# The 128x128 mix of projected tokens: three products of rounded operands in place of one fp32 product

## The chip, the cores and the metric

The kernel runs on one core of one Trainium2 chip. The metric is the time of one execution on the device in microseconds (us), as the median of several runs. A profile is one execution recorded by the hardware profiler; its span goes from the first instruction to the last.

## The reference, cut to what matters

Thirty-two sequences of 128 tokens with 512 features pass four residual blocks. The change is in the product that joins the first two: attention pooling, and the down-projection of an adapter chosen by the sequence's id.

```
attn_in = tanh(hidden @ W1 + b1)                 # block 1
p       = softmax(masked scores)
x1      = x + (p @ x) / cnt
z       = relu(x1 @ Wd[profile] + bd)            # block 2
y       = x1 + z @ Wu[profile] + bu
x2      = x1 + layernorm(y) * g + b
...                                              # block 3: a reaction and diffusion stencil
h       = gelu(x3 @ W1 + b1)                     # block 4: 512 -> 2048 -> 384 shared + 128 of an expert
out     = x3 + concat(h @ W2 + b2, h @ We[index] + be)
```

With A = softmax / cnt + identity, x1 = A x. The kernel doesn't multiply x1 by Wd. It projects first, u = x Wd (128 tokens x 128), and then mixes the projected tokens, z^T = u^T A^T, which is one 128x128 by 128x128 product for each sequence.

## The kernel before, in words

Sequences go in 16 pairs, p = 0 to 15. `step(p)` runs block 4 of pair p in 16 slots t; each slot makes one 128-wide piece of the hidden layer for both sequences (256 columns). Blocks 1 to 3 of the next pair, s = p + 1 (the "front"), are spread over the same slots by the table `STEADY`. Its entries are pairs of slots, the first for sequence j = 0, the second for j = 1. Those of interest: `u` at 2 and 5 (projection), `pt` at 4 and 6 (the weights A are turned, that is transposed), `pool` at 5 and 7 (the mix, then the pooling product), `up` at 7 and 9.

An accurate product is made in one of two ways. A **plain fp32** product is one call on fp32 operands; the trace shows it as two records. A **split** product rounds each operand to the type fp32r (`hi`), takes the difference to the original, rounded too (`lo`), and adds three fp32r products, hi hi, hi lo and lo hi; each is one record. Block 4 (`mlp_in`, L1098, 256 columns; `mlp_out`, L1131 and L1136, 512 columns), the hidden layer of the attention (L1275), the pooling and the up-projection (`split_product`, L1192 to L1196, 512 columns) are split products in the loop. The projection (`project`, L1164, 128 columns), the scores (L1154) and the mix (`mix_projected`, L1175, 128 columns) are plain.

The order on TensorE in one slot is fixed by hand:

```
mlp_in(p, t)
front_piece(p, t)      # slot 5: mix and pooling of j = 0, then projection of j = 1
mlp_out(p, t - 1)      # slot 7: up-projection of j = 0, then mix and pooling of j = 1
```

Each engine runs its own list in order and meets the others at semaphores. Around the mix of sequence j before the change:

- TensorE projects u into PSUM (`u_of[0]`, in the tile `turn`). ScalarE copies it to `th` (`copy_u`, L602).
- TensorE turns `prob` (the weights A) into PSUM (`small`, L1170). ScalarE copies that back to `prob` as fp32 (`copy_weights`, L607) and rounds it to `side_hi` (`round_weights`, L611). VectorE makes `side_lo` from both (`split_side_lo`, L807); the pooling product needs these two.
- TensorE mixes `th` and `prob` into `zT_of[0]` (L1175), and runs the pooling product right after.

`th` and `prob` are reused in each pair. The loop over p = 1 to 14 makes the fronts of pairs 2 to 15, so 28 sequences; pairs 0 and 1 have their own code with plain products.

Of the kernel before, what the change touches and what calls it, by code (L numbers as in the profile page):

```python
# [5 lines left out]
F32 = mybir.dt.float32  # L6
# [63 lines left out]
def need(eng, sem, n):  # L70

    if isinstance(n, int) and n <= 0:
        return
    eng.wait_ge(sem, n)


def build(nc, x, xT, ids, kept_src, once_src, l0_w1, dw, uw, ub, lng, lnb,
          w1, w2, b2, we, be, out):
    with ExitStack() as ctx:
        def sb(name, shape, dt=F32):  # L80
            return ctx.enter_context(nc.sbuf_tensor(name, shape, dt))
# [4 lines left out]
        def sem(name):  # L86
            return ctx.enter_context(nc.semaphore(name))
# [2 lines left out]

        shapes = dict(w1=[P, DC, HID], w2e=[P, HC, W2C], l0_w1=[P, DC, P])
        with ExitStack() as loaded:
            w1_raw, w2e_raw, l0_w1_raw = (loaded.enter_context(nc.sbuf_tensor(f"{n}_raw", shape, F32))
                                                  for n, shape in shapes.items())
        w1_lo, w2e_lo, l0_w1_lo = (sb(f"{n}_lo", shape, F32R) for n, shape in shapes.items())
        w1_hi, w2e_hi, l0_w1_hi = (sb(f"{n}_hi", shapes[n], F32R) for n in ("w1", "w2e", "l0_w1"))
        xT_raw = sb("xT_raw", [P, DC * TOK])
        res = sb("res", [P, 2, D])  # L100
# [55 lines left out]
        rows_z, cols_z = (w1_raw[:, 0, (HC - 2 + i) * P:(HC - 1 + i) * P] for i in range(2))  # L156
        ones_row, ub_rows = w1_raw[0:1, 2, (HC - 2) * P:(HC - 1) * P], [xT_v[0:1, 2 * j:2 * j + 2, :] for j in range(2)]
        pens_next = w1_raw[:, 1, (HC - 2) * P:HC * P].rearrange("p (j n) -> p j n", j=2)
        th = sb("th", [P, TOK])
        prob = sb("prob", [P, 2, P])  # L160
        vrep = sb("vrep", [P, P])
        ident = sb("ident", [P, P])
        after = sb("after", [P, P], BF16)
# [41 lines left out]
        def th_of(j):  # L205
            return th[:, j * P:(j + 1) * P]

        def h_slot(t):
            return h_ps[t % 2][:, 0:TOK]

# [14 lines left out]
        hid_done, th_made, sc_done = sem("hid_done"), sem("th_made"), sem("sc_done")  # L225
        pen_made, ms_made, nmax_made = sem("pen_made"), sem("ms_made"), sem("nmax_made")
        exp_made, den_made, rden_made = sem("exp_made"), sem("den_made"), sem("rden_made")
        soft_made, pT_done, at_made = sem("soft_made"), sem("pT_done"), sem("at_made")
        u_done, u_copied = sem("u_done"), sem("u_copied")

# [319 lines left out]
        def _(act):  # L550
# [47 lines left out]
            def copy_u(s, j, source):  # L598

                act.wait_ge(u_done, 2 * s + j + 1)  # L600
                act.wait_ge(sc_done, s + 1)
                act.copy(th_of(j), source).then_inc(u_copied, 1)  # L602

            def copy_weights(s, j, source):

# [1 line left out]
                act.copy(prob[:, j, :], source).then_inc(at_made, 1)  # L607

            def round_weights(s, j):
                act.wait_ge(up_done, 2 * s + j - 1)  # L610
                act.copy(side_hi[j][:, :], small[:, :]).then_inc(side_hi_made[j], 1)  # L611

# [75 lines left out]
            def step(p, front):  # L688
                s = p + 1
                more = front and not (isinstance(s, int) and s == NPAIR - 1)  # L690
                first = isinstance(p, int) and p == 0
                for t in range(HC):
                    hidden(p, t)
                    if isinstance(p, int) and p == SPLIT_HID_FROM - 2 and t == SPLIT_L0_AT:
                        act.copy(l0_w1_hi[:, :, :], l0_w1_raw[:, :, :]).then_inc(l0_hi_made, 1)
                    if front and not first and t == 0:
                        attention_in(s)
                    if front and not first and t == 1:
                        exponentials(s)
                    for j in range(2 if front else 0):  # L700
                        if t == STEADY["split_x"][j] and not first:
                            split_x(s, j)
                        if t == STEADY["u"][j] and not first:
                            copy_u(s, j, u_of[0])
                        if t == STEADY["pt"][j]:
                            copy_weights(s, j, at_of[0])
                            if not first:
                                round_weights(s, j)
                        if t == STEADY["pool"][j] and first:
                            plain_bottleneck(s, j, zT_of[0])  # L710
                        if t == STEADY["pool"][j] and not first:
                            bottleneck(s, j)
                            split_up(s, j)
                        if t == STEADY["q"][j]:
                            reaction(s, j)
                    if first and t in HI_BLOCKS:
                        split_w1_hi(HI_BLOCKS[t], 2)
                        split_w2_hi(HI_BLOCKS[t], 2)
                    for c in FIRST_SPLITS.get(t, ()) if first else ():
                        split_experts_hi(1, c)  # L720
                    if not first and experts_at(t, SPLIT_EXPERTS):
                        ahead, c = experts_at(t, SPLIT_EXPERTS)
                        if front or not ahead:
                            split_experts_hi(p + ahead, c)
                if front:
                    split_turned(s, 0)
                if more and not first:
                    split_xT(s + 1)
                if front:
                    split_turned(s, 1)  # L730
# [11 lines left out]
        def _(dve):  # L742
# [80 lines left out]
            def hidden(p, t):  # L823
                n = HC * p + t
                dve.wait_ge(gelu_made, n + 1)
                if not (isinstance(p, int) and p == 0 and t < 2):
                    dve.wait_ge(out_done, n - 1)
                if t < HI_FROM and not (isinstance(p, int) and p == 0):
                    dve.tensor_copy(h_hi[:, t % 2, :], h_slot(t)).then_inc(hi_by_dve, 1)  # L829
                    dve.wait_ge(hi_by_dve, HI_FROM * (p - 1) + t + 1)  # L830
                dve.tensor_tensor(h_lo[:, t % 2, :], h_slot(t), h_hi[:, t % 2, :].bitcast(F32),  # L831
                                  ALU.subtract).then_inc(h_lo_made, 1)

            def penalties(s, steps=(0, 1, 2)):

# [175 lines left out]
            def step(p, front):  # L1011
# [3 lines left out]
                for t in range(HC):  # L1015
# [14 lines left out]
                    for j in range(2 if front else 0):  # L1030
                        k = 2 * s + j
                        if t == STEADY["split_x"][j] and not first:
                            split_wide_lo(xt[:, j, :], j, 2 * (s - SPLIT_FROM) + 1)
                        if t == STEADY["pt"][j] and not first:
                            split_side_lo(small[:, :], j, 2 * (s - SPLIT_FROM) + 1)
                        if t == STEADY["up"][j]:
                            add_up_bias(s, j)
                            moments(s, j)
                        if t == STEADY["pool"][j]:
                            base(s, j)  # L1040
                        if t == STEADY["pool"][j] and not first:
                            split_side_lo(zT_of[0], j, 2 * (s - SPLIT_FROM) + 2)
                            split_wide_lo(adapter(k)[1], j, 2 * (s - SPLIT_FROM) + 2)
                        if t == STEADY["norm"][j]:
                            scale(s, j)
                            normalise(s, j)
                        if t == STEADY["react"][j]:
                            react(s, j)
                        if t == STEADY["mix"][j]:
                            add_columns(s, j)  # L1050
                            add_rows(s, j)
# [27 lines left out]
        def _(pe):  # L1079
# [88 lines left out]
            def turn_weights(s, j, dst):  # L1168
                pe.wait_ge(soft_made, 2 * s + j + 1)
                pe.transpose(dst, prob[:, j, :], ident[:, :]).then_inc(pT_done, 1)  # L1170

            def mix_projected(s, j, dst):
                pe.wait_ge(at_made, 2 * s + j + 1)
                pe.wait_ge(u_copied, 2 * s + j + 1)
                pe.matmul(dst, th_of(j), prob[:, j, :], start=True, stop=True).then_inc(zT_done, 1)  # L1175
# [86 lines left out]
            def front_piece(p, t):  # L1262
# [17 lines left out]
                for j in range(2):  # L1280
                    k = 2 * s + j
                    if t == STEADY["u"][j] and not (isinstance(p, int) and p == 0):
                        pe.wait_ge(dw_in[j], 16 * (s + 1))
                        pe.wait_ge(xT_in, 16 * s)
                        pe.wait_ge(u_copied, k)
                        pe.wait_ge(x3T_lo_made, 2 * s)
                        project(s, j, u_of[0])
                    if t == STEADY["pt"][j]:
                        need(pe, side_lo_made[1 - j], 2 * (s - SPLIT_FROM) - 1 + 2 * j)
                        pe.wait_ge(at_made, k)  # L1290
                        turn_weights(s, j, at_of[0])
                    if t == STEADY["pool"][j]:
                        if j == 1:
                            pe.wait_ge(z_made, k)
                            need(pe, side_lo_made[0], 2 * (s - SPLIT_FROM) + 2)
                        mix_projected(s, j, zT_of[0])
                        pe.wait_ge(x3T_lo_made, 2 * s)
                        if isinstance(p, int) and p == 0:
                            plain_pool(s, j)
# [79 lines left out]
```

## Time and profile before

| | |
|---|---|
| median of 3 runs | 877.98 us (875.12 to 878.09) |
| the profiled execution, its own time | 874.66 us |
| its span | 872.8 us |
| mean granted clock of TensorE | 1.000 of full |
| TensorE busy | 866.5 us, 99% of the span |
| VectorE busy | 621.3 us, 71% |
| ScalarE busy | 464.2 us, 53% |
| GpSimd busy | 112.6 us, 13% |
| busy share of the DMA engines by the main queue's packets | 48.0% |

Busy time counts instructions in work, with overlap inside TensorE's pipeline taken out of the sum for the engine, but not out of the duration of a single matmul: a record of 274 ns can follow its neighbour after 110 ns. The pace of a stream is therefore read from starts, or from the chain of waits, which gives each piece the time until the next one.

### The profile page before, as it was taken

How to read it: one execution, taken by the hardware profiler on the slowest of the kernel's cores; microseconds unless marked ns; L12 is line 12 of the kernel's file. 1: busy time of each engine (PE TensorE's matmuls, PEld its weight loads, DVE VectorE, ACT ScalarE, POOL GpSimd, SP SyncE). 2: the span in 40 equal slices, each digit the busy share in tenths (PEclk: the TensorE clock that was granted, in tenths of full speed). 3: DMA queues.
4: the chain of work that ended last, by engine and by line, in shares of the span. 5: the costliest groups of instructions: out<-in, count | busy, mean ns of one | idle time of the engine just before them, and what ended most of it. 6: DMA issues, size and time to landing. Idle time of an engine off the chain costs nothing.

```text
span 872.8 us, 18906 instructions
## 1 busy us (share of the span) xinstructions
PE 866.5 (99%) x5524; PEld 780.3 (89%) x5524; DVE 621.3 (71%) x1299; ACT 464.2 (53%) x990; POOL 112.6 (13%) x161
## 2 busy tenths in 40 slices
PE   9999999999999999999999999999999999999998
PEld 6888999999899999999999999999999999998997
DVE  6889577776867868687685777768778686776721
ACT  2865546455555654646555465555555546455432
POOL 4030111110111100111001111001111001110100
PEclk9999999999999999999999999999999999999999
DMA  8985453644636345363544536445363453633300
GB/s 283 332 280 169 120 153 115 171 132 126 161 108 198 103 139 157 115 191 103 148 145 128 161 113 167 135 126 150 112 198 101 140 164 111 186 107 109 100 2 24
DMA packets 145512, 126.21 MB, mean 145 GB/s; under 512 B 12552, under 2 KB 113544, under 8 KB 145486
## 3 DMA queue, kind: packets, MB, share of 16 engines
q1 hardware_dynamic: 144798, 125.61, 48.0%
q10 hardware_dynamic: 688, 0.30, 0.1%
q8 instruction: 11, 0.18, 0.1%
q14 instruction: 15, 0.12, 0.0%
HBM read 101.75 MB, written 8.39 MB: 126 GB/s over the span
## 4 chain that ended last, share of the span: by engine, by line
PE 98%; DVE 1%; ACT 0%; issue 0%; DVEq 0%; ACTq 0%
PE h_ps L1098 42%; PE acc L1131 27%; PE acc L1136 13%; PE turn L1164 3%; PE sc L1275 2%; PE sc L1154 1%; PE wide L1184 1%; PE sc L1175 1%; PE wide L1192 1%; PE turn L1192 1%; PE wide L1194 1%; PE turn L1194 1%; PE turn L1196 1%; PE wide L1196 1%; PE turn L1184 1%; PE small L1217 1%
## 5 line engine op out<-in xcount | busy, mean ns | idle before, releaser
L571 ACT ACTIVATE h_hi<-h_ps,kept 128x256 fp32r<-128x256 f32 x196 | 93.4, 476 | 293.7 <-PE h_ps L1098 293.7
L831 DVE TENSOR_TENSOR h_lo<-h_ps,h_hi 128x256 fp32r<-128x256 f32 x256 | 108.0, 422 | 173.7 <-ACT h_ps L573 171.7
L1131 PE MATMUL acc<-w2e_hi,h_hi 128*128 128x512 f32 x510 | 211.8, 415 | 0.0
L1131 PE MATMUL acc<-w2e_lo,h_hi 128*128 128x512 f32 x510 | 201.1, 394 | 0.0
L1098 PEld LDWEIGHTS h_ps<-x3T_hi,w_hi 128*128 128x128 f32 x1024 | 155.7, 189 | 19.9
L1098 PE MATMUL h_ps<-x3T_hi,w_lo 128*128 128x256 f32 x1024 | 164.5, 283 | 0.0
L1098 PE MATMUL h_ps<-x3T_lo,w_hi 128*128 128x256 f32 x1024 | 164.5, 283 | 0.0
L1098 PE MATMUL h_ps<-x3T_hi,w_hi 128*128 128x256 f32 x1024 | 163.1, 282 | 0.0
L1136 PE MATMUL acc<-w2e_hi,h_lo 128*128 128x512 f32 x510 | 158.4, 391 | 0.0
L573 ACT ACTIVATE h_ps<-h_ps,kept 128x256 f32<-128x256 f32 x256 | 114.7, 448 | 54.6 <-PE h_ps L1098 48.1
L1098 PEld LDWEIGHTS h_ps<-x3T_lo,w_hi 128*128 128x128 f32 x1024 | 141.0, 191 | 0.0
L1098 PEld LDWEIGHTS h_ps<-x3T_hi,w_lo 128*128 128x128 f32 x1024 | 140.7, 191 | 0.1
L1136 PEld LDWEIGHTS acc<-w2e_hi,h_lo 128*128 128x128 f32 x510 | 95.6, 188 | 22.6 <-DVE h_lo L831 0.6
L798 DVE TENSOR_TENSOR w2e_lo<-w2e_raw,w2e_hi 128x512 fp32r<-128x512 f32 x120 | 106.0, 884 | 6.3 <-ACT w2e_hi L563 6.2
L1131 PEld LDWEIGHTS acc<-w2e_lo,h_hi 128*128 128x128 f32 x510 | 96.6, 189 | 13.8 <-issue 0.7
L1131 PEld LDWEIGHTS acc<-w2e_hi,h_hi 128*128 128x128 f32 x510 | 96.4, 189 | 13.2 <-issue 0.7
L525 POOL TENSOR_TENSOR res<-x,b_sb 128x384 f32<-128x384 f32 x32 | 33.4, 1044 | 323.1 <-DMA out_x<-res 303.9
L563 ACT CAST w2e_hi<-w2e_raw 128x512 fp32r<-128x512 f32 x120 | 74.4, 621 | 0.0
L510 POOL TENSOR_TENSOR rstd<-vpe,half 128x1 f32<-128x1 f32 x32 | 18.8, 588 | 309.4 <-DVE vpe L921 309.4
L514 POOL TENSOR_TENSOR ya<-xt 128x510 f32<-128x510 f32 x31 | 32.2, 1037 | 82.8 <-DVE xt L935 82.8
L803 DVE TENSOR_TENSOR scratch<-xt,scratch 128x512 fp32r<-128x512 f32 x28 | 27.9, 998 | 20.4 <-ACT scratch L596 20.4
L829 DVE CAST h_hi<-h_ps 128x256 fp32r<-128x256 f32 x60 | 25.2, 420 | 10.2 <-ACT h_ps L573 10.2
(197 smaller groups left out, 1013.6 us busy)
## 6 DMA issues: line engine op xcount, KB each, us to landing
w2e_raw<-in_we SPq DMA_DIRECT2D x256, 128.0 KB, 2.2
scratch<-xt SPq DMA_DIRECT2D x60, 224.0 KB, 3.5
xt<-in_x SPq DMA_DIRECT2D x16, 512.0 KB, 3.6
out_x<-res SPq DMA_DIRECT2D x32, 256.0 KB, 2.1
lnb_sb<-in_lnb SPq DMA_DIRECT2D x31, 256.0 KB, 4.3
uw_sb<-in_uw SPq DMA_DIRECT2D x31, 256.0 KB, 4.6
lng_sb<-in_lng SPq DMA_DIRECT2D x31, 256.0 KB, 4.2
dw_sb<-in_dw SPq DMA_DIRECT2D x30, 256.0 KB, 3.5
```

The source lines that it names most:

```text
L514: pool.tensor_tensor(ya[:, j, 1:D - 1], xt[:, j, 0:D - 2], xt[:, j, 2:D], ALU.add).then_inc(nb_made, 1)
L525: pool.tensor_tensor(res[:, j, 0:SH], x3[:, j, 0:SH], b2_sb[:, :], ALU.add).then_inc(res_made, 1)
L563: act.copy(experts_of(w2e_hi, c), experts_of(w2e_raw, c)).then_inc(e_hi_made, 1)
L571: act.activation(h_hi[:, t % 2, :], h_slot(t), ACT.Gelu, bias=b1_sb[:, t:t + 1]).then_inc(hi_by_act, 1)
L573: act.activation(h_slot(t), h_slot(t), ACT.Gelu, bias=b1_sb[:, t:t + 1]).then_inc(gelu_made, 1)
L798: dve.tensor_tensor(experts_of(w2e_lo, c), experts_of(w2e_raw, c), experts_of(w2e_hi, c).bitcast(F32), ALU.subtract).then_inc(e_lo_made, 1)
L803: dve.tensor_tensor(wide_lo[j], source, wide_hi[j].bitcast(F32), ALU.subtract).then_inc(wide_lo_made[j], 1)
L831: dve.tensor_tensor(h_lo[:, t % 2, :], h_slot(t), h_hi[:, t % 2, :].bitcast(F32), ALU.subtract).then_inc(h_lo_made, 1)
L1098: last = pe.matmul(h_slot(t), w[:, c, t * P:(t + 1) * P], v[:, c, :], start=(c == 0 and i == 0), stop=(c == DC - 1 and i == 2))
L1131: pe.matmul(acc[j][:, :], h_hi[:, t % 2, j * P:(j + 1) * P], w[:, t, cols], start=(t == 0 and i == 0), stop=False)
L1136: last = pe.matmul(acc[j][:, :], h_lo[:, t % 2, j * P:(j + 1) * P], w2e_hi[:, t, cols], start=False, stop=(t == HC - 1))
L1164: last = pe.matmul(dst, xT_of(s)[:, c, j * P:(j + 1) * P], adapter(2 * s + j)[0][:, c, :], start=(c == 0), stop=(c == DC - 1))
```

## The change

From pair 2 on, the mix is a split product as well.

- ScalarE rounds u to fp32r as it copies it (`u_hi`, in `th_r`), in place of the fp32 copy. `th_r` and `prob_r` lie at the same addresses as `th` and `prob`.
- VectorE has a new instruction per sequence, `split_u`, ahead of `split_side_lo` in slots 4 and 6: `u_lo` = u from PSUM minus `u_hi`, written where `prob` of that sequence lay.
- ScalarE no longer copies the turned weights to `prob`; it rounds them only.
- TensorE runs three products of 128 columns (`mix_split`) where it ran one plain one, and waits for `u_hi`, both halves of the weights and `u_lo`.

```diff
-        th = sb("th", [P, TOK])
-        prob = sb("prob", [P, 2, P])
+        def u_hi(j):
+            return th_r[:, j * P:(j + 1) * P]
+        def u_lo(j):
+            return prob_r[:, j, :]
...
-                act.copy(th_of(j), source).then_inc(u_copied, 1)
+                act.copy(th_of(j) if isinstance(s, int) and s < 2 else u_hi(j), source).then_inc(u_copied, 1)
...
             def round_weights(s, j):
+                act.wait_ge(pT_done, 2 * s + j + 1)
...
-                            copy_weights(s, j, at_of[0])
-                            if not first:
+                            if first:
+                                copy_weights(s, j, at_of[0])
+                            else:
                                 round_weights(s, j)
...
+            def split_u(s, j):
+                dve.wait_ge(u_copied, 2 * s + j + 1)
+                dve.wait_ge(pT_done, 2 * s + j + 1)
+                dve.tensor_tensor(u_lo(j), u_of[0], u_hi(j).bitcast(F32), ALU.subtract).then_inc(u_lo_made, 1)
...
                         if t == STEADY["pt"][j] and not first:
+                            split_u(s, j)
                             split_side_lo(small[:, :], j, 2 * (s - SPLIT_FROM) + 1)
...
+            def mix_split(s, j, dst):
+                n = 2 * (s - SPLIT_FROM) + 1
+                pe.wait_ge(u_copied, 2 * s + j + 1)
+                pe.wait_ge(side_hi_made[j], n)
+                pe.wait_ge(side_lo_made[j], n)
+                pe.wait_ge(u_lo_made, n + j)
+                for i, (u, at) in enumerate(((u_hi(j), side_hi), (u_hi(j), side_lo), (u_lo(j), side_hi))):
+                    last = pe.matmul(dst, u, at[j][:, :], start=(i == 0), stop=(i == 2))
+                last.then_inc(zT_done, 1)
...
                         pe.wait_ge(u_copied, k)
+                        need(pe, u_lo_made, k - 2 * SPLIT_FROM)
...
-                        pe.wait_ge(at_made, k)
+                        pe.wait_ge(at_made, k if isinstance(s, int) and s < SPLIT_FROM else 2 * SPLIT_FROM)
...
-                        mix_projected(s, j, zT_of[0])
+                        if isinstance(p, int) and p == 0:
+                            mix_projected(s, j, zT_of[0])
+                        else:
+                            mix_split(s, j, zT_of[0])
```

## Rows read from the trace of the kernel before

**Rows 1.** The page: span, engines' busy time, TensorE's clock in 40 slices.

```profile
span 872.8 us, 18906 instructions
PE 866.5 (99%) x5524; PEld 780.3 (89%) x5524; DVE 621.3 (71%) x1299; ACT 464.2 (53%) x990; POOL 112.6 (13%) x161
...
PEclk9999999999999999999999999999999999999999
```

**Rows 2.** The page: the chain that ended last, by engine.

```profile
PE 98%; DVE 1%; ACT 0%; issue 0%; DVEq 0%; ACTq 0%
```

**Rows 3.** Busy time of each engine in one pair, us and (instructions).

```profile
454.00:507.10 53.10, 53.10 (x346) 48.36 (x345) 38.70 (x82) 28.72 (x62) 6.45 (x8) 1.00 0.47 141
```

**Rows 4.** The chain's longest pieces: start us, us, what; first and last L1275.

```profile
135.30 1.50 PE sc L1275 x12
...
772.71 1.49 PE sc L1275 x12
```

**Rows 5.** The chain from 412 to 420 us, slots 4 and 5.

```profile
415.10 1.43 PE h_ps L1098 x12
416.53 0.23 PE sc L1175 x2
416.75 0.23 PE wide L1192
...
417.22 0.23 PE wide L1196
417.45 0.89 PE turn L1164 x8
```

**Rows 6.** Groups by line and shape: busy us, mean ns, idle before.

```profile
L1175 PE MATMUL sc<-prob,th 128*128 128x128 f32 x62 | 11.9, 274 | 0.0
L807 DVE TENSOR_TENSOR side_lo<-small,side_hi 128x128 fp32r<-128x128 f32 x28 | 8.2, 291 | 0.0
```

**Rows 7.** TensorE in order of time, two windows: start, us; products of one column.

```profile
24.26 0.47 PE L1250 MATMUL acc<-xt,w_raw 128*128 128x1 f32 x3
...
24.37 0.36 PE L1250 MATMUL acc<-xt,w_raw 128*128 128x1 f32 x2
```

**Rows 8.** TensorE's weight loads in order of time, the same place, two windows.

```profile
24.23 0.30 PEld L1250 LDWEIGHTS acc<-xt,w_raw 128*128 128x128 f32 x2 [0.24 <-issue]
...
24.34 0.30 PEld L1250 LDWEIGHTS acc<-xt,w_raw 128*128 128x128 f32 x2
```

**Rows 9.** The chain around the scores, a plain product of 256 columns.

```profile
403.82 0.43 PE sc L1154 x2
```

**Rows 10.** VectorE in order of time, slots 4 and 5 of one pair.

```profile
414.98 0.29 DVE L807 TENSOR_TENSOR side_lo<-small,side_hi 128x128 fp32r<-128x128 f32 x1
415.50 0.69 DVE L798 TENSOR_TENSOR w2e_lo<-w2e_raw,w2e_hi 128x512 fp32r<-128x512 f32 x1 [0.23 <-ACT w2e_hi L563]
417.56 0.42 DVE L831 TENSOR_TENSOR h_lo<-h_ps,h_hi 128x256 fp32r<-128x256 f32 x1 [1.37 <-ACT h_ps L573]
```

**Rows 11.** ScalarE in order of time, the same place.

```profile
414.51 0.27 ACT L607 COPY prob<-small 128x128 f32<-128x128 f32 x1
414.67 0.27 ACT L611 CAST side_hi<-small 128x128 fp32r<-128x128 f32 x1
...
416.57 0.47 ACT L571 ACTIVATE h_hi<-h_ps,kept 128x256 fp32r<-128x256 f32 x1 [1.10 <-PE h_ps L1098]
```

**Rows 12.** Weight loads of three mixes: slot 7, slot 5, slot 7.

```profile
105.70 0.41 PEld L1175 LDWEIGHTS sc<-prob,th 128*128 128x128 f32 x2
...
416.25 0.31 PEld L1175 LDWEIGHTS sc<-prob,th 128*128 128x128 f32 x2
...
424.40 0.41 PEld L1175 LDWEIGHTS sc<-prob,th 128*128 128x128 f32 x2
```

**Rows 13.** VectorE in order of time, slot 6 of two pairs.

```profile
104.95 0.28 DVE L807 TENSOR_TENSOR side_lo<-small,side_hi 128x128 fp32r<-128x128 f32 x1
...
422.54 0.29 DVE L807 TENSOR_TENSOR side_lo<-small,side_hi 128x128 fp32r<-128x128 f32 x1
```

More of the change, by code:

```diff
@@ L87, in sem @@
             return ctx.enter_context(nc.semaphore(name))
-        shapes = dict(w1=[P, DC, HID], w2e=[P, HC, W2C], l0_w1=[P, DC, P])
+        shapes = dict(w1=[P, DC, HID], w2e=[P, HC, W2C], l0_w1=[P, DC, P], th=[P, TOK], prob=[P, 2, P])
         with ExitStack() as loaded:
-            w1_raw, w2e_raw, l0_w1_raw = (loaded.enter_context(nc.sbuf_tensor(f"{n}_raw", shape, F32))
-                                                  for n, shape in shapes.items())
-        w1_lo, w2e_lo, l0_w1_lo = (sb(f"{n}_lo", shape, F32R) for n, shape in shapes.items())
+            w1_raw, w2e_raw, l0_w1_raw, th, prob = (loaded.enter_context(nc.sbuf_tensor(f"{n}_raw", shape, F32))
+                                                    for n, shape in shapes.items())
+        w1_lo, w2e_lo, l0_w1_lo, th_r, prob_r = (sb(f"{n}_lo", shape, F32R) for n, shape in shapes.items())
         w1_hi, w2e_hi, l0_w1_hi = (sb(f"{n}_hi", shapes[n], F32R) for n in ("w1", "w2e", "l0_w1"))
@@ L227, in build @@
         exp_made, den_made, rden_made = sem("exp_made"), sem("den_made"), sem("rden_made")
+        u_lo_made = sem("u_lo_made")
         soft_made, pT_done, at_made = sem("soft_made"), sem("pT_done"), sem("at_made")
```

## The prediction

> **What bounds the kernel now.** I read the page first, for who is busy and at what clock. TensorE works 99% of the span and the granted clock is at its full level, 2.4 GHz, in every slice [rows 1]. The chain that ended last lies on TensorE for 98% [rows 2]. Then I took one pair of the steady loop: TensorE has work in all of its 53.10 us, VectorE in 38.70, ScalarE in 28.72 [rows 3]. The attention's hidden product comes once a pair, first at 135.30 and, twelve pairs on, at 772.71, so a pair takes 637.41 / 12 = 53.12 us [rows 4]. The loop therefore costs what TensorE's list costs. A us added to that list is a us added to the time, and other engines count only where they make TensorE wait.
>
> Last I looked at the place of the change. In the chain the order is the 12 products of the hidden layer, the mix, the pooling, the projection, with no gap between them [rows 5]. The pace to read there is time per record: 1.43 / 12 = 0.119 us for a rounded product of 256 columns, 0.23 us for one of 512, 0.89 / 8 = 0.111 us for a plain record of 128 columns, and 0.22 to 0.23 us for the two records of the mix. I use 0.22. The duration of a mix record, 274 ns [rows 6], is latency and not pace.
>
> **TensorE's part.** The loop makes 28 sequences (the split of the weights comes x28 [rows 6]), and each loses one plain mix, 0.22 us, and gets three rounded products of 128 columns. The trace has no rounded product under 256 columns, so the new price is bounded from both sides.
>
> Lower bound: if only the streaming counted, 128 columns would take half of what 256 take, 0.119 / 2 = 0.06 us, and three 0.18 us. That would be 0.04 us less than now.
>
> But each product comes with a weight load of its own, of 128x128 like all others. What that alone costs stands in the opening, where the stencil has products of a single column. Three of them are left at 24.26 and two at 24.37 us, so they start 0.11 us apart, though one column streams in next to nothing [rows 7]. Their loads start 0.11 us apart too, at 24.23 and 24.34 [rows 8], at the full clock [rows 1]. So a product that streams shorter than 0.11 us waits for its weights, and 0.11 is its floor. The plain records of 128 columns are just at the floor (0.111), the rounded ones of 256 just above it (0.119).
>
> Upper bound: a rounded product of 128 columns that goes through the array as a plain one does. The plain mix costs 0.22 us in all, and a plain product of 256 columns 0.43 us [rows 9], while the rounded one of 256 takes 0.119, about a quarter. If the rounded form had that saving only when it is wide, three narrow ones would cost 3 x 0.22 = 0.66 us, 0.44 more than now.
>
> I take the floor, because it is read on products of the same load and a shorter stream, and let the next wider rounded product cap it: 0.11 to 0.119, middle 0.115. Three take 0.345 us, 0.125 more than the 0.22 that goes. Over 28 sequences that is +3.5 us (+3.1 at 0.11, +3.8 at 0.119).
>
> The Trainium skill, TensorE: Matmul & The Clock Gate, section LDWEIGHTS (loading the stationary operand), has the rule that a load takes its number of columns divided by 1.2 GHz, 107 ns for 128; it speaks against this change, and the single-column products (0.11 us) agree. The same page, section Back-to-back issue gap, gives about 81 ns per product of 128 columns in a stream of loads and products; by that figure three would take an estimated 0.243 us and the sum would be +0.6 us. The rows here show no pair of 128x128 fp32 loads closer than 0.11 us, so I let the rows decide.
>
> **VectorE's part.** `split_u` has the shape of the split behind it: 128x128 from PSUM, 0.29 us [rows 6], 28 x 0.29 = 8.1 us more for an engine with 14 us free in each pair [rows 3]. Its place is after `h_lo` of slot 4, before `side_lo`. Its inputs are there: u was copied two slots before (one for j = 1), and the turned weights that it waits for are those the next instruction needs anyway. Behind it stand `side_lo`, the low half of the experts' weights, and the next `h_lo`. `side_lo` ends 0.29 later, at 415.27 + 0.29 = 415.56 [rows 10]; the mix loads its weights at 416.25 [rows 12], where it now needs `side_lo` and `u_lo` before its first product. Before, the cover was 0.98 us, after it is 0.69. In slot 6 `side_lo` ends at 422.83 [rows 13], the mix loads at 424.40 [rows 12]: 1.57 us, then 1.28. The two figures repeat through the loop. The tightest place is slot 6 of the first loop pass, where VectorE also splits the attention's weights: 105.23 [rows 13] against 105.70 [rows 12], 0.47 us, then 0.18. The experts' split waits 0.23 us on ScalarE today [rows 10], so most of the delay is absorbed there, and the next `h_lo` has 1.37 us of idle time before it [rows 10]. I cost VectorE's part at nothing. Without that cover it would be 0.29 us per sequence, 8.1 us in all.
>
> **ScalarE's part.** The copy of the turned weights goes, 28 x 0.27 = 7.6 us; the rounding starts at its place, 0.16 us sooner [rows 11]. Nothing waits for it sooner: ScalarE idles 1.10 us for TensorE ahead of the next GELU [rows 11]. Rounding u instead of copying it is one instruction for one. Worth: nothing. The new wait of `round_weights` is the one that the removed copy had.
>
> **Waits and memory on TensorE.** The mix has four waits instead of two, all for values made at least 0.18 us before. The projection runs behind four waits today, and in the chain it starts with the end of the product before it (417.22 + 0.23 = 417.45 [rows 5]), so satisfied waits are free. The projection's new wait is for `u_lo` of earlier mixes, which TensorE itself has already passed. The PSUM tile of u is read until slot 4 or 6 instead of 2 or 5; its next writers are the projection in slot 5 and the pooling in slot 7, both behind the mix that waits for that reader. No DMA is added or moved.
>
> **Sum.** 0 + 0 + 3.5 us. Against the profiled execution, 874.66 us with 1.9 us around its span of 872.8: 878.2 us. The median of the runs shown, 877.98, is 3.3 us above that execution, so for a median I write 877.98 + 3.5 = 881.5 us, +0.4%. The bound for a change that this kernel's measurement can tell is 0.5%, 4.4 us. My forecast is a small loss inside it.
>
> **The rivals.**
> 1. *Narrow rounded products run at the plain pace* (the other side: clearly slower). For it: no rounded product under 256 columns appears anywhere in the trace, so the saving of a factor near four is seen only from 256 up. Against it: the rounded rate holds for 512 and 256 alike (0.23 and 0.119), as if it went by the type. Price: 28 x 0.44 = +12.3 us, 890.3 us. It decides once a narrow product takes more than (0.22 + 4.4 / 28) / 3 = 0.126 us. The Trainium skill, FP8 and Floating Point Precision, section TensorE Precision Notes, counts four passes for true FP32 and a truncation to FP22 for the reduced form; it names the type and no width, which speaks against this rival.
> 2. *The load hides after all* and three products cost 0.18 us: 28 x -0.04 = -1.1 us, 876.9 us. For it, the third product is followed by one of 512 columns, under which one load can hide; against it, loads of one shape stand 0.11 us apart with nothing to stream [rows 8]. By the figure of 81 ns (the Trainium skill, TensorE: Matmul & The Clock Gate, section Back-to-back issue gap) the estimate would be +0.6 us, 878.6; this rival's chance covers that too.
> 3. *The splits come late.* If `side_lo` had no cover, each mix would wait 0.29 us for `split_u`: +8.1, with the 3.5 above 889.6 us. It would need VectorE to run 0.69 us behind in slot 4, and it has 1.37 us of idle time in every such slot [rows 10]. Only the one place with 0.18 us left can slip, and costs some 0.1 us.
>
> **How the numbers follow.** The weight-load floor has 0.62, rival 1 0.22, rival 2 0.08, rival 3 0.04, others 0.04. The floor's own range with the scatter of the runs (875.1 to 878.1) is 878 to 882, and rival 2 reaches down to 876. These hold 0.70, too little, so the range must take in rival 1: 876 to 891. Of the floor's 0.62 I give 0.12 to a measured loss over 0.5%, since 0.4% is near the bound. Slower: 0.12 + 0.22 + 0.04 + 0.02 = 0.40. Faster: 0.04, out of rival 2 and others. Same: 0.56.
>
> **What would show it.** In the profile after, the three products should stand 0.11 to 0.12 us apart and take 0.33 to 0.36 us in the chain; the pair should take 53.12 + 2 x 0.125 = 53.37 us; `split_u` should last 0.29 us; TensorE should wait for neither `u_lo` nor `side_lo`. A pace of 0.22 us per narrow product makes the forecast wrong by rival 1, one under 0.08 us by rival 2, and idle time before the mix by rival 3.

## The result, and the profile after

| | before | after |
|---|---|---|
| median of 20 runs | 876.52 us (874.51 to 879.63) | 878.77 us (877.44 to 882.28) |
| ratio after / before | | 1.0028, 95% interval 1.0017 to 1.0038 |
| span of the profiled execution | 872.8 us | 876.1 us |
| one pair of the loop | 53.12 us | 53.34 us |

The change makes the kernel slower by 0.28%, some 2.5 us by the ratio (1.5 to 3.3) and 2.25 us between the two medians. That is less than the 0.5% that the prediction took as the bound, but the interval excludes no change.

The first view of the kernel after is the page, its span and busy times; [rows 1] has the same lines of before.

```profile
span 876.1 us, 19072 instructions
...
PE 869.4 (99%) x5552; PEld 783.1 (89%) x5552; DVE 623.1 (71%) x1327; ACT 459.5 (52%) x962; POOL 112.8 (13%) x161
```

TensorE has 28 records more (28 times three in place of two), VectorE 28 more, ScalarE 28 fewer. TensorE is as full as before. Next, the chain's longest pieces, which answer to [rows 4]: the attention's hidden product of the first and of the twelfth pair after it.

```profile
135.76 1.48 PE sc L1301 x12
...
775.83 1.47 PE sc L1301 x12
```

640.07 / 12 = 53.34 us a pair against 53.12: 0.22 us for two mixes, so 0.11 us each, and 28 x 0.11 = 3.1 us of the 3.3 us between the two spans. In both kernels this length repeats from pair to pair within 0.01 us, and it doesn't see the opening, so the experiments below are read by it.

The busy time of that pair, the view of [rows 3] (us and instructions for PE, PEld, DVE, ACT, POOL, then the granted clock):

```profile
455.80:509.14 53.34, 53.34 (x347) 48.60 (x347) 38.81 (x84) 28.37 (x60) 6.44 (x8) 1.00 0.48 140
```

TensorE has work in all of it. The chain at the mix, which answers to [rows 5]:

```profile
416.65 1.44 PE h_ps L1114 x12
418.09 0.28 PE sc L1195 x3
418.37 0.28 PE wide L1218
418.66 0.23 PE wide L1220
```

Read by line, the three narrow products take 0.28 us. But the wide product behind them takes 0.28 too, where it took 0.23 before [rows 5]: the wait for its own load is booked on it. The mix costs both, 0.28 + 0.05 = 0.33 us. The weight loads in order of time show why:

```profile
417.81 0.19 PEld L1195 LDWEIGHTS sc<-side_hi,th_lo 128*128 128x128 f32 x1
417.93 0.19 PEld L1195 LDWEIGHTS sc<-side_lo,th_lo 128*128 128x128 f32 x1
418.04 0.19 PEld L1195 LDWEIGHTS sc<-side_hi,prob_lo 128*128 128x128 f32 x1
418.15 0.19 PEld L1218 LDWEIGHTS wide<-scratch,side_hi 128*128 128x128 f32 x1
418.26 0.19 PEld L1220 LDWEIGHTS wide<-scratch,side_hi 128*128 128x128 f32 x1
418.50 0.19 PEld L1222 LDWEIGHTS wide<-scratch,side_lo 128*128 128x128 f32 x1
```

Each load starts 0.11 us after the one before, through all three narrow products, and only behind the wide product does the distance grow to 0.24 us. The products' own groups (busy us, mean ns, idle before) say the same:

```profile
L1195 PE MATMUL sc<-side_hi,prob_lo 128*128 128x128 f32 x28 | 7.7, 274 | 0.0
L1195 PE MATMUL sc<-side_lo,th_lo 128*128 128x128 f32 x28 | 7.6, 273 | 0.0
L1195 PE MATMUL sc<-side_hi,th_lo 128*128 128x128 f32 x28 | 6.2, 223 | 0.0
```

The first product, whose weights were loaded under a product of 256 columns, is recorded with 223 ns; the other two with 273, 0.05 us more, which is 0.11 of load less 0.06 of streaming. No idle time stands before any of them. VectorE in order of time at slot 4, the answer to [rows 10]:

```profile
416.53 0.28 DVE L847 TENSOR_TENSOR prob_lo<-turn,th_lo 128x128 fp32r<-128x128 f32 x1
416.73 0.28 DVE L817 TENSOR_TENSOR side_lo<-small,side_hi 128x128 fp32r<-128x128 f32 x1
416.93 0.68 DVE L808 TENSOR_TENSOR w2e_lo<-w2e_raw,w2e_hi 128x512 fp32r<-128x512 f32 x1
419.12 0.42 DVE L841 TENSOR_TENSOR h_lo<-h_ps,h_hi 128x256 fp32r<-128x256 f32 x1 [1.51 <-ACT h_ps L581]
```

`split_u` takes 0.28 us and delays the next instruction by 0.20. `side_lo` ends at 417.01, the mix loads at 417.81.

### The profile page after: what moved, and what is told of

Read it like the earlier page. It is cut to its first block, busy times and chain, and to the rows that moved or that the text cites. A ratio compares the mean times of both kernels' runs of the same rounds, so it can differ in the third digit from the quotient of the medians.

```text
span 876.1 us, 19072 instructions
## 1 busy us (share of the span) xinstructions
PE 869.4 (99%) x5552; PEld 783.1 (89%) x5552; DVE 623.1 (71%) x1327; ACT 459.5 (52%) x962; POOL 112.8 (13%) x161
## 4 chain that ended last, share of the span: by engine, by line
PE 98%; DVE 1%; DMA 1%; ACT 0%; issue 0%; DVEq 0%; ACTq 0%
PE h_ps L1114 42%; PE acc L1147 27%; PE acc L1152 13%; PE turn L1180 3%; PE sc L1301 2%; PE sc L1195 1%; PE sc L1170 1%; PE wide L1210 1%; PE wide L1218 1%; PE turn L1218 1%; PE wide L1220 1%; PE turn L1222 1%; PE turn L1220 1%; PE wide L1222 1%; PE turn L1210 1%; DMA xT_raw<-in_ub 1%
```

## The experiments

The theory (A) is that a product of 128 columns or fewer costs the 0.11 us in which one weight load follows another, so that the change swaps 0.22 for 0.33 us. The rivals: the price goes by columns (B), it is a fixed cost of each product whatever is loaded (C, in `e7_turn`), or the time goes on VectorE's split (C in the text of `e1_two`). Every product in these kernels brings one load, so A and C give the same time in all runs but `e7_turn`. A pair is taken as in the result, from first to last hidden product of the attention, over twelve pairs (eleven where said). Ratios are to the kernel before, on the same chip, from 10 to 12 executions of each run (four of `e3_six`, two of `e9_nine`).

| run | pair, us | expected by A | ratio (95% interval) |
|---|---|---|---|
| before | 53.12 | | |
| the change | 53.34 | | 1.0028 (1.0017 to 1.0038) |
| e1_two | 53.13 | 53.12 | 1.0001 (0.9982 to 1.0021) |
| e2_half | 53.33 | 53.34 | 1.0042 (1.0024 to 1.0060) |
| e3_six | 54.02 | 54.00 | 1.0165 (1.0136 to 1.0194) |
| e4_helper | 53.12 | 53.12 | 0.9992 (0.9978 to 1.0007) |
| e5_shared | 53.13 | 53.14 | 0.9998 (0.9981 to 1.0015) |
| e6_weave | 53.37 | 53.34 | 1.0032 (1.0016 to 1.0049) |
| e7_turn | 53.31 | 53.29 | 1.0039 (1.0022 to 1.0055) |
| e8_one_load | 52.92 | 52.91 | 0.9969 (0.9955 to 0.9983) |
| e9_nine | 54.72 | 54.5 | 1.0283 (1.0250 to 1.0317) |

**Two products for three.**

```diff
-                for i, (u, at) in enumerate(((u_hi(j), side_hi), (u_hi(j), side_lo), (u_lo(j), side_hi))):
+                for i, (u, at) in enumerate(((u_hi(j), side_hi), (u_hi(j), side_lo))):
```

> The changed kernel with the third narrow product (u_lo with the rounded weights) left out of each mix; that term of the result is missing. Theory A, each narrow rounded product costs the 0.11 us in which a weight load follows another: the pair goes from 53.34 to 53.12 us and the time back to that of the kernel before (2 x 0.11 = 0.22, the price of the plain mix). Theory B, a narrow product costs its streaming of 0.06 us and the added time comes from elsewhere (waits for the new split, other engines): the pair loses 0.12 us to 53.22. Theory C, the time goes by what VectorE must split: no change, since its split is still made.

The pair went from 53.34 to 53.13 us ((778.44 - 140.92) / 12), the time to that of before. One narrow product is worth 0.11 us, and VectorE's split, still made, costs nothing. The chain has, for the two products and the wide one behind them,

```profile
422.20 0.18 PE sc L1195 x2
422.38 0.28 PE wide L1218
```

0.46 us, as before with the plain mix (0.23 + 0.23 [rows 5]).

**Half the columns in each product.**

```diff
-                    last = pe.matmul(dst, u, at[j][:, :], start=(i == 0), stop=(i == 2))
+                    last = pe.matmul(dst[:, 0:P // 2], u, at[j][:, 0:P // 2], start=(i == 0), stop=(i == 2))
```

> The changed kernel with each of the three narrow products cut from 128 to 64 columns; the other half of the mix is left out. Theory A, the weight load sets the price: nothing changes, the pair stays at 53.34 us. Theory B, the price goes by columns at the pace of 0.11 us for 128: three halves save 0.165 us a mix, 0.33 us a pair, and the pair falls to 53.01 us, below the kernel before.

The pair stayed, at 53.33 us ((775.67 - 189.00) / 11). Half the columns of the mix save nothing, so B falls. The records moved as A has it: the first product is shorter by 29 ns, the other two are as long as they were, as if they waited for loads.

```profile
L1195 PE MATMUL sc<-side_hi,prob_lo 128*128 128x64 f32 x28 | 7.7, 276 | 0.0
L1195 PE MATMUL sc<-side_lo,th_lo 128*128 128x64 f32 x28 | 7.7, 275 | 0.0
L1195 PE MATMUL sc<-side_hi,th_lo 128*128 128x64 f32 x28 | 5.4, 194 | 0.0
```

TensorE in order of time, the first and second narrow product of one mix, here and in the change:

```profile
417.80 0.20 PE L1195 MATMUL sc<-side_hi,th_lo 128*128 128x64 f32 x1
417.83 0.28 PE L1195 MATMUL sc<-side_lo,th_lo 128*128 128x64 f32 x1
...
417.93 0.23 PE L1195 MATMUL sc<-side_hi,th_lo 128*128 128x128 f32 x1
417.99 0.27 PE L1195 MATMUL sc<-side_lo,th_lo 128*128 128x128 f32 x1
```

The second starts 0.03 us after 64 columns and 0.06 after 128. The streaming is shorter with fewer columns, but the pair isn't. This also speaks against C, by which 0.11 us would lie between the two starts.

**Six products of half the columns.**

```diff
+                for half in (slice(0, P // 2), slice(P // 2, P)):
-                    last = pe.matmul(dst, u, at[j][:, :], start=(i == 0), stop=(i == 2))
+                        last = pe.matmul(dst[:, half], u, at[j][:, half], start=(i == 0), stop=(i == 2))
```

> The changed kernel with each narrow product cut into two of 64 columns, six products a mix, the same result. Theory A, price by weight load: three more loads, 0.33 us a mix and 0.66 us a pair, so the pair is 54.00 us and the time 9.2 us above that of the changed kernel. Theory B, price by columns: no change, 53.34 us.

54.02 us ((784.40 - 136.18) / 12): 0.68 us for six more products a pair, 0.113 each, with the same columns in all. Its span was 885.4 us, 9.3 above that of the change. The loads keep their distance through all six: the first at 421.65, the fifth and sixth, and the wide product's at 422.32.

```profile
421.65 0.19 PEld L1196 LDWEIGHTS sc<-side_hi,th_lo 128*128 128x128 f32 x1
...
422.10 0.19 PEld L1196 LDWEIGHTS sc<-side_lo,th_lo 128*128 128x128 f32 x1
422.21 0.19 PEld L1196 LDWEIGHTS sc<-side_hi,prob_lo 128*128 128x128 f32 x1
422.32 0.19 PEld L1219 LDWEIGHTS wide<-scratch,side_hi 128*128 128x128 f32 x1
```

**VectorE's part alone**, in the kernel before.

```diff
+            def split_u(s, j):
+                dve.wait_ge(u_copied, 2 * s + j + 1)
+                dve.wait_ge(pT_done, 2 * s + j + 1)
+                dve.tensor_tensor(ya[:, j, 0:P].bitcast(F32R), u_of[0], th_of(j), ALU.subtract).then_inc(u_lo_made, 1)
...
                         if t == STEADY["pt"][j] and not first:
+                            split_u(s, j)
                             split_side_lo(small[:, :], j, 2 * (s - SPLIT_FROM) + 1)
...
+                        need(pe, u_lo_made, k - 2 * SPLIT_FROM + 1)
                         mix_projected(s, j, zT_of[0])
```

> The kernel before with VectorE's part of the change alone: a subtraction of the same shape as split_u (128x128 from PSUM), at the same place, TensorE waits for it ahead of the plain mix, ScalarE keeps its copy. Theory A and B: VectorE's part is covered by 0.69 us or more, the pair stays at 53.12 us and the time at that of before. If it has no cover: 0.28 us a sequence, the pair at 53.68 us, +7.8 us.

The pair is that of before, 53.12 us, and so is the time. The added split is free at this place.

**Two loads for the same three terms.**

```diff
-        side_hi = [sb("side_hi0", [P, P], F32R), sb("side_hi1", [P, P], F32R)]
-        side_lo = [sb("side_lo0", [P, P], F32R), sb("side_lo1", [P, P], F32R)]
+        side = [sb("side0", [P, 2 * P], F32R), sb("side1", [P, 2 * P], F32R)]
+        side_hi, side_lo = [a[:, 0:P] for a in side], [a[:, P:2 * P] for a in side]
...
+                pe.matmul(zT_wide, u_hi(j), side[j][:, :], start=True, stop=True)
+                last = pe.matmul(dst, u_lo(j), side_hi[j][:, :], start=False, stop=True, skip_group_check=True)
...
+            def sum_mix(s, j):
+                dve.wait_ge(zT_done, 2 * s + j + 1)
+                dve.tensor_copy(prob[:, j, :], zT_rest).then_inc(z_part, 1)
+                dve.wait_ge(z_part, 2 * (s - SPLIT_FROM) + j + 1)
+                dve.tensor_tensor(zT_rest, zT_of[0], prob[:, j, :], ALU.add).then_inc(z_summed, 1)
```

> The same three terms from two weight loads: u_hi is the stationary operand once, for both halves of the weights side by side (256 columns), and u_lo with the rounded weights adds 128 columns to the first half; VectorE adds the two halves of the result with two more instructions. Theory A, price by weight load and by columns only above it: 0.119 + 0.11 = 0.23 us, 0.10 less than three loads; the pair falls from 53.34 to 53.14 us, the time by 2.8 us to about that of the kernel before. Theory B, price by columns (384 as now): the pair stays at 53.34 us. If VectorE's two added instructions of 0.28 us delay TensorE, the pair grows by up to 1.1 us.

53.13 us ((773.47 - 135.87) / 12), and the time of before. All three terms are there, 384 columns as in the change, with a load and a product fewer. VectorE's two added instructions cost nothing. The chain prices 256 columns at 0.12 us and the narrow product with its successor as before:

```profile
417.16 0.12 PE sc L1204
417.28 0.06 PE sc L1205
417.35 0.29 PE wide L1228
```

**Narrow and wide products woven.**

```diff
+                narrow = ((u_hi(j), side_hi), (u_hi(j), side_lo), (u_lo(j), side_hi))
+                broad = ((side_hi, wide_hi), (side_hi, wide_lo), (side_lo, wide_hi))
+                for i in range(3):
+                    u, at = narrow[i]
+                    z = pe.matmul(dst, u, at[j][:, :], start=(i == 0), stop=(i == 2), skip_group_check=True)
+                    a, v = broad[i]
+                    x1 = pe.matmul(x1_of[j], a[j][:, :], v[j], start=(i == 0), stop=(i == 2), skip_group_check=True)
```

> The changed kernel with the three narrow products woven between the three wide products of the pooling: narrow, wide, narrow, wide, narrow, wide. Theory A1, a load starts only when the product before it starts, so one load at a time is ahead: each narrow product still lasts as long as the load of the wide one behind it, 0.11 us; the pair stays at 53.34 us. Theory A2, loads can run further ahead, under the 0.23 us of a wide product: the narrow ones then cost their 0.06 us of streaming, and the pair falls by 2 x 3 x 0.05 = 0.3 us to 53.04 us.

53.37 us ((777.91 - 137.45) / 12), nothing gained and 0.03 us lost. Each narrow product is now recorded at its short length (221 to 225 ns) and takes 0.06 us in the chain, but each wide one behind it takes 0.28:

```profile
419.96 0.06 PE sc L1211
420.02 0.29 PE wide L1213
420.31 0.06 PE sc L1211
420.37 0.28 PE wide L1213
```

The same place in order of time, TensorE and its loads:

```profile
419.79 0.22 PE L1211 MATMUL sc<-side_hi,th_lo 128*128 128x128 f32 x1
...
419.80 0.19 PEld L1213 LDWEIGHTS wide<-scratch,side_hi 128*128 128x128 f32 x1
419.91 0.19 PEld L1211 LDWEIGHTS sc<-side_lo,th_lo 128*128 128x128 f32 x1
420.15 0.19 PEld L1213 LDWEIGHTS wide<-scratch,side_hi 128*128 128x128 f32 x1
```

So only one load is ahead: that of the wide product starts when the narrow one does, and 0.06 us of streaming can't cover its 0.11. The second form of A, loads further ahead, falls. Where the 0.03 us went isn't shown. The Trainium skill, TensorE: Matmul & The Clock Gate, Part 2, has the next tile's weights go to a background buffer while the present product runs; one buffer ahead agrees with these rows.

**A shorter load behind the third product.**

```diff
                             mix_split(s, j, zT_of[0])
+                            if j == 0:
+                                turn_weights(s, 1, at_of[0])
```

> The changed kernel with the turning of the second sequence's weights moved from slot 6 to right behind the third narrow product of the first sequence. The load of a turning is recorded with 0.139 us against 0.19, 0.05 us shorter. Theory A1, a narrow product lasts as long as the load behind it: the third product costs 0.06 in place of 0.11 us, the pair falls by 0.05 to 53.29 us. Theory C, a fixed cost for each product of 0.11 us, whatever is loaded behind it: 53.34 us as before.

53.31 us ((775.65 - 135.92) / 12): 0.03 us less, between A (0.05) and C (0). In the chain the turning took 0.13 us there, where it takes 0.11 in slot 4, so part of the gain went back. A saving of 0.03 us is three times the spread of the pair's length, but the 0.05 us expected was the difference of two recorded lengths, and a load's recorded length isn't its pace. In the trace of before, four products in a row that turn x (L1184) have the same short loads, 0.139 us, and these follow each other at 0.11 us all the same, (289.75 - 289.32) / 4:

```profile
289.32 0.46 PEld L1184 LDWEIGHTS turn<-ident,x 128*128 128x128 f32 x4
...
289.75 0.19 PEld L1131 LDWEIGHTS acc<-w2e_hi,h_hi 128*128 128x128 f32 x1
```

So this run decides little. What speaks against C is the starts 0.03 and 0.06 us apart. No run has a product without a load of its own, and C is weakened, not refuted.

**One load in the mix.** The kernel with shared loads, less one line.

```diff
-                last = pe.matmul(dst, u_lo(j), side_hi[j][:, :], start=False, stop=True, skip_group_check=True)
```

> The kernel with shared loads, with the product of u_lo left out (u is rounded, the weights are not; VectorE still makes u_lo and adds the two halves): one weight load and 256 columns in each mix. Theory A: 0.119 us a mix, 0.11 less than with shared loads and 0.10 less than the plain mix, so the pair is 53.13 - 0.22 = 52.91 us and the time 2.8 us under the kernel before. Theory B, price by columns at 0.11 us for 128: 0.22 us, 53.12 us and the time of before.

52.92 us ((772.11 - 137.11) / 12), and 873.13 us against 875.90 on the same chip, ratio 0.9969. It is the only kernel here faster than before, by 2.8 us, and pays with the term u_lo A_hi: u enters the mix rounded.

```profile
417.33 0.12 PE sc L1204
417.45 0.23 PE wide L1227
```

With 256 columns the load behind is covered: the wide product is back at 0.23 us.

**Cover used up.** Eight more subtractions ahead of `split_u`.

```diff
+                for i in range(4):
+                    dve.tensor_tensor(ya[:, j, i * P:(i + 1) * P], u_of[0], u_hi(j).bitcast(F32), ALU.subtract).then_inc(extra, 1)
+                dve.wait_ge(extra, 8 * (s - SPLIT_FROM) + 4 * j + 4)
+                for i in range(4):
+                    dve.tensor_tensor(ya[:, j, i * P:(i + 1) * P], u_of[0], u_hi(j).bitcast(F32), ALU.subtract)
```

> The changed kernel with eight more subtractions of the same shape on VectorE ahead of split_u, a delay of 8 x 0.20 us and a wait, 1.7 us. The trace of the changed kernel shows 0.80 us of cover before the mix in slot 5 (417.01 to 417.81) and 1.39 us in slot 7 (424.67 to 426.06). Theory A, VectorE costs nothing up to its cover and all that is above: 0.9 + 0.3 us, the pair goes from 53.34 to about 54.5 us. If TensorE waited for VectorE already in the changed kernel, the pair would grow by the full 3.4 us to 56.7.

54.72 us ((798.12 - 141.44) / 12), 1.38 us more than the change, for some 3.4 us of added work on VectorE: about 2 us of it was covered, near the 0.80 + 1.39 = 2.19 us read off the trace. TensorE's first narrow product now has idle time, 14.0 of the 14 x 1.38 = 19.3 us that the loop grew, and its releaser is mostly `side_lo`:

```profile
L1200 PE MATMUL sc<-side_hi,th_lo 128*128 128x128 f32 x28 | 8.3, 297 | 14.0 <-DVE side_lo L817 12.0 <-issue 2.0
```

This is what a late split looks like, and the trace of the change has none of it.

## Why the prediction was right or wrong

The median, 878.77 us, lies in the range of 876 to 891 and in the 878 to 882 given to the floor, and the loss is inside the 0.5%, as forecast. The mechanism held: TensorE's list grew by the price of weight loads, and no other engine counted. Sizes failed. The forecast of 881.5 us is 2.7 us too high, and the growth forecast over the median at hand, 3.5 us, was 2.25 us between the medians. Two steps carry 1.9 of the 2.7 us.

- *The base*, the larger one. The step is "The median of the runs shown, 877.98, is 3.3 us above that execution, so for a median I write 877.98 + 3.5". Over 20 executions the kernel before has 876.52, 1.9 us above the profiled one. This is 1.5 us of the 2.7. Three executions were too few: of the 29 of the kernel before beside the first experiments, the 12 with a mean granted clock of 1.000 have a median of 874.97 us, the 9 with 0.995 or 0.996 one of 878.53 us. The profiled execution had 1.000. The clocks of the three are not on record, but two of them took 878 us, so that they were of the second kind is likely and not shown. Against the profiled executions, both with 1.000, the forecast growth was 3.5 and the growth of the span 3.3.
- *The term of the three products.* I put a narrow product at 0.115 us, the middle between the floor and the rounded product of 256 columns, and the three at 0.345; they take 0.33, the floor itself. The growth in a mix is 0.11 us and not 0.125, the sum +3.1 us and not +3.5. The two ends were 3.1 and 3.8: the low one held. The cap was no neighbour at all, since its 0.119 us carry 256 columns of streaming, which 128 don't have.

The rest, 3.1 against the medians' 2.25, lies within the interval of 1.5 to 3.3 us, and its cause stays open.

The bound of 0.5% for "a change that this kernel's measurement can tell" was too wide as well: 20 executions of each kernel tell 0.28% from nothing.

What held:

- TensorE's list sets the time: every edit but the last (`e9_nine`) moved the pair by what it did to TensorE's list, from 52.92 to 54.02 us.
- The floor read on the products of one column (0.11 us) carried over to rounded products of 64 and 128 columns, 0.113 us apiece in the run with six.
- VectorE at nothing: shown twice, by the split alone in the old kernel and by nine in the new one. The cover was larger than I wrote, 0.80 us and not 0.69 in slot 5, because a following instruction starts 0.20 us after the split and not 0.28. In the tightest place it was 0.25 us (105.77 to 106.02) for 0.18.
- ScalarE at nothing: its copy went, and no gain shows; no run tests this alone.

The rivals. The first, narrow rounded products at the plain pace of 0.22 us, would have been a pair of 54.0 us; it got 0.22 of the chance and is refuted, 0.11 us was measured. The rounded form is cheap at 128 columns too, 0.06 us of streaming; only the loads hide that. The Trainium skill, FP8 and Floating Point Precision, section TensorE Precision Notes, gives true FP32 four passes through the array and the reduced form a truncation to FP22; a rounded product at about a quarter of the plain one's price (0.119 for 0.43 us at 256 columns) agrees. This rival is also the reason for the wide range: without it, the range would have ended at 882. The second rival, the load hidden, is refuted by the 0.33 us of the three products, and by the woven order, which gave each narrow product a wide one on either side. The Trainium skill, TensorE: Matmul & The Clock Gate, section Back-to-back issue gap, gives about 81 ns for a product of 128 columns in a stream; this kernel's 4-byte operands show 113 ns for each product added in the run with six. The third rival, late splits, shows only when VectorE has eight instructions more.

## What to carry to other kernels

Where TensorE is full, count weight loads beside columns: the runs agree with a product that costs the longer of its own streaming and the load behind it, here 0.11 us. So splitting a plain 128-column product into three rounded ones costs time (0.33 for 0.22 us). At 256 columns the same split should pay (3 x 0.119 = 0.36 for 0.43 us [rows 9]); this is an estimate from two rows, and no run here tests it. If a narrow product must be split, put the two halves of the moving operand side by side under one load; here this brought the time back to that of the plain product, and no lower with all three terms. And read a price on the extreme case that the trace has, here the product of one column, rather than between it and a neighbour that is bound by something else.

## What else the runs showed

The chain books the wait for a weight load on the product that waits, not on the short one ahead of it: by line, the three products cost 0.28 us, and 0.05 more stand on the pooling product, which the change doesn't touch. A sum by line would have given 0.06 instead of 0.11 us for the change.

The opening differs between executions more than the change is worth. The first of the hidden products of the loop's series began at 135.30 us in one and at 140.92 us in another (the run with two products, whose granted clock from 15 to 30 us was 0.77 on average, against 1.00 in the profiles of before and of the change), so that its span of 878.5 us looks slower than the change's 876.1, while its pair is shorter by 0.21 us.

```profile
15.00:30.00 15.00, 12.91 (x33) 6.76 (x34) 6.36 (x16) 3.66 (x9) 2.16 (x3) 0.77 1.05 331
```
